# Mixture of experts on 35 tiles of chosen tokens instead of all tokens through all experts, in a Flamingo block on one core

## The chip, the core and the metric

The kernel runs on one core of one Trainium2 chip. The metric is the device time of one launch in microseconds (us), the median of several runs. The engines are TensorE (PE; PEld is its weight load), VectorE (DVE), ScalarE (ACT), GpSimd (POOL) and SyncE (SP), which issues nearly all transfers between DRAM and on-chip memory.

## What is computed

x has 8 blocks of 128 tokens, D = 256 values each (1,024 tokens); ctx has the same shape. Two layers, each attention and then a feed-forward part, each part read through a layernorm and added back through a tanh gate. Layer 0: an attention over channels and a gated FFN of 768 with fp8 weights. Layer 1: attention of 16 heads over all tokens of ctx, with q, k, v and the probabilities rounded to integers, and then the part that the change is about, a mixture of 12 experts (`K` = 3 for a token, hidden size 640):

```python
logits = einsum('bsh,he->bse', x, Wr) + br
probs = softmax(logits); top_vals, top_idx = top_k(probs, K)
ew = softmax(top_vals)
for e in range(E):                      # E = 12, K = 3
    sel = top_idx == e; mask = sel.any(axis=-1); cnt = sel.sum()
    w_e = sum(where(sel, ew, 0.0)) / maximum(cnt, 1)
    h = relu(x @ w1[e] + b1[e])         # 256 -> 640
    h = h @ w2[e] + b2[e]               # 640 -> 256
    out = out + mask[..., None] * (w_e * h)
pooled = out.mean(axis=1)
phi = sigmoid(relu(pooled @ Wp1 + bp1) @ Wp2 + bp2)
return out * (1.0 - (phi > 0.7)[:, :, None] * 0.8)
```

An expert's output counts only for the tokens that chose it: 3 x 1,024 = 3,072 pairs of token and expert of 12 x 1,024. The weight w_e is one number per expert, a mean over all tokens.

## The kernel before

It is written engine by engine: each engine has its own program, its instructions run in the order written, and semaphores tie the engines together. Precise products use two f16 halves of each operand (high, and the low rest, after scaling) and three matmuls per pair: high x high, high x low, low x high (`split_mm`, L570 to L579).

**Attention.** After a setup of some 128 us, all earlier stages run as one pipeline in `body(b, ...)`: block b goes through the 16 heads s of layer 1's attention, while steps of later blocks (layer 0's attention, whose u*z matmuls are L647, its FFN L666, queries, layernorms) are set between the heads at fixed s. POOL, PE, ACT and DVE loop over b = 1 to 4 and have the other blocks unrolled. A head is a chain over the engines: PE scores (L702), DVE row maximum (L1341), POOL the bias of the exponent (L501), ACT exp (L1083), POOL rounding to 255 steps (L492, written one head later), PE transposes (L713), ACT or DVE moves them (L1078, L1348), PE product with v (L721). POOL's order in a head: the bias of head s, then the rounding of the head before.

**Experts.** SP loads an expert's two weight matrices (`load_expert`, L431 and L433; 640 KB each, f32) into one of two buffers when the buffer's last expert has been split. POOL splits it (`split_expert`, L553 to L557: two operations scale all 1,280 columns of a matrix, one subtracts), after PE is done with the expert that used that buffer. PE runs `hidden` (for each 512 tokens and each of 5 column tiles of 128, six matmuls of 512 columns) and `outputs` (for each block 15 matmuls of 256 columns). ACT applies relu and bias (L1192), DVE splits the hidden values (`split_hidden`, L1647 and L1649) and adds each block's output times the token's coefficient (`add_outputs`, L1655). The coefficient is zero for a token that did not choose the expert, so every expert sees every token.

**Router.** After the last block PE forms the logits; DVE finds the three largest (L1592, `max_index` behind it), forms softmaxes, the 0/1 mask and w_e (L1597 to L1627) while PE already works on the first expert. At the end PE sums over the tokens (L1001), DVE scales the sums (L1702), the gate phi is formed, DVE writes the output (L1714) and SP stores 8 blocks of 128 KB (L450). L1043 and L1050 are two of ACT's moves from PSUM in earlier stages, 512 and 128 wide; L418 is a load of attention weights in the setup; L600 is register arithmetic in PE's loop; L1464 a small scaling of constants by DVE.

Of the kernel before, what the change touches and what calls it, by code (L numbers as in the profile page):

```python
# [24 lines left out]
def flamingo_gated_two_layers(  # L25
# [23 lines left out]
    with ExitStack() as stack:  # L49
# [25 lines left out]
        scratch = sb("scratch", [P, 9600])  # L75


        stage = sb("stage", [P, 2 * KC * F + FT * D])
        xs = sb("xs", [P, NB, D])
        cs_flat = sb("cs_flat", [P, NB * D])  # L80
        cs = view(cs_flat, 0, [P, NB, D])
# [11 lines left out]
        brs = sb("brs", [P, E])  # L93
# [9 lines left out]
        b1e = [sb(f"b1e{i}", [P, IT]) for i in range(2)]  # L103
        wattn_flat = sb("wattn_flat", [P, KC * 4 * D])
        wattn = view(wattn_flat, 0, [P, KC, 4 * D])
        wah = sb("wah", [P, KC, 4 * D], F16)
        wal = sb("wal", [P, KC, 4 * D], F16)
# [4 lines left out]
        wffn16_flat = sb("wffn16_flat", [P, NF // 2])  # L112
        wffn16 = view(wffn16_flat, 0, [P, NF], F16)
# [29 lines left out]
        kT_flat = sb("kT_flat", [P, NPAIR * T // 2])  # L143
        kT = view(kT_flat, 0, [P, NPAIR, T], BF16)
# [6 lines left out]
        vint = sb("vint", [P, NB, D], BF16)  # L151
# [5 lines left out]
        xn = [sb(f"xn{k}", [P, D]) for k in range(4)]  # L157

        csb = sb("csb", [P, D])
        qh = sb("qh", [P, D], F16)  # L160
        ql = sb("ql", [P, D], F16)
        qmh = sb("qmh", [P, HA, D], F16)
        qml = sb("qml", [P, HA, D], F16)
        kh = sb("kh", [P, D], F16)
        kl = sb("kl", [P, D], F16)
        vT = sb("vT", [P, KC, 2, P])
        msb = sb("msb", [P, 2, P])
        mT = sb("mT", [P, 2 * P], BF16)
        pA = view(stage, 0, [P, NJ, 2, KC, D])
        rz = sb("rz", [P, D])  # L170
        uz = sb("uz", [P, D])

        xh = sb("xh", [P, KC, P], F16)
        xl = sb("xl", [P, KC, P], F16)
        xqh = sb("xqh", [P, KC, P], F16)
        xql = sb("xql", [P, KC, P], F16)
        th = sb("th", [P, FT, P])
        fa = sb("fa", [P, FT, P])
        fh = sb("fh", [P, FT, P], F16)
        fl = sb("fl", [P, FT, P], F16)  # L180
        yb = sb("yb", [P, D])

        qf = sb("qf", [P, D])
# [4 lines left out]
        qst = sb("qst", [P, H, 64], BF16)  # L188
        qT = sb("qT", [P, NPAIR, 2, P], BF16)
# [6 lines left out]
        ex_flat = sb("ex_flat", [P, IT * T // 2])  # L196
        ex = view(ex_flat, 0, [P, NE, T])
        p16 = sb("p16", [P, NP, T], F16)
        pT = sb("pT", [P, 2, NB, P], BF16)
        on = sb("on", [P, D])  # L200
        oh = sb("oh", [P, KC, P], F16)
        ol = sb("ol", [P, KC, P], F16)
# [16 lines left out]
        eq = sb("eq", [P, NB, E])  # L219
        wq_ = sb("wq_", [P, NB, E])  # L220
        rw = sb("rw", [P, NB, 2 * E])
        cnt = sb("cnt", [P, E])
        we = sb("we", [P, E])
        coef = sb("coef", [P, NB, E])
        coef_s = sb("coef_s", [P, NB, E])
        cT = view(scratch, 8192, [P, T])[0:E, :]
        acc = view(scratch, 0, [P, NB, D])
        w1f = [view(wattn_flat, 0, [P, KC, I]), view(kT_flat, 0, [P, KC, I])]
        w2f = [view(cs_flat, 0, [P, IT, D]), view(kT_flat, KC * I * 4, [P, IT, D])]
        WB = KC * I * 2  # L230
        w1h = [view(scratch, 16384 + i * WB, [P, KC, I], F16) for i in range(2)]
        w1l = [view(scratch, 16384 + (2 + i) * WB, [P, KC, I], F16) for i in range(2)]
        w2h = [view(scratch, 16384 + (4 + i) * WB, [P, IT, D], F16) for i in range(2)]
        w2l = [view(scratch, 16384 + (6 + i) * WB, [P, IT, D], F16) for i in range(2)]
        TW = 512
# [777 lines left out]
        def _(act):  # L1013
# [181 lines left out]
            with act.Fori(0, E // 2) as e2:  # L1195
                for par in range(2):
                    expert(2 * e2 + par, par)
# [548 lines left out]
```

## Time and profile before

| | before |
|---|---|
| runs | 963.55, 965.56 and 973.16 us, median 965.56 |
| profiled execution | span 965.3 us |
| busy PE, PEld, DVE, ACT, POOL | 758.0, 502.7, 688.0, 462.3, 377.1 us |
| share of the span | 79%, 52%, 71%, 48%, 39% |
| stages | setup to 128, attention to 569, last block's tail to 587, experts to 951, end to 965 us |
| attention's 441 us | busy PE 330.3, DVE 337.5, ACT 339.2, POOL 219.7 |
| chain that ended last | PE 44%, DVE 19%, DVE's queue 12%, ACT 11%, issue 8%, POOL 4% |

A busy time is the sum over an engine's instructions in the profiled execution; the stages run from one engine's first row of a kind to the next kind's. The granted clock (PEclk) is a share of TensorE's full speed: 1.00 is 2.4 GHz, 0.50 is 1.2 GHz; in a stretch with both it is the mean.

### The profile page before, as it was taken

The numbers are of one execution on the slowest core, as the hardware profiler recorded it, in microseconds if no ns is written. First come the engines' busy times: TensorE is split into PE (matmuls) and PEld (weight loads), VectorE is DVE, ScalarE is ACT, GpSimd is POOL, SyncE is SP. The second block draws the span as 40 slices with busy tenths as digits, with TensorE's granted clock in tenths as the row PEclk, the third lists the DMA queues.
The fourth block names the chain that finished last, engine by engine and source line by source line (L and its number), as shares of the span: only waits on it lengthen the run. The fifth ranks groups of instructions, "written<-read, shape, count | busy, mean of one in ns | idle before, by whom it ended". The sixth has DMA issues, their size and how long they took to land.

```text
span 965.3 us, 17960 instructions
## 1 busy us (share of the span) xinstructions
PE 758.0 (79%) x6589; PEld 502.7 (52%) x6647; DVE 688.0 (71%) x1170; ACT 462.3 (48%) x728; POOL 377.1 (39%) x497
## 2 busy tenths in 40 slices
PE   1964858869688696886966656999999999999996
PEld 1543435545455454554544432656666556666565
DVE  5577377787877878778677647576778877678853
ACT  2332255877768777687788961121212221212220
POOL 4003053553736436355345574044224444233400
PEclk9975789899988998889997976899999999999997
DMA  7000000000000000010000013010111110110001
GB/s 258 1 1 1 1 1 1 2 1 2 0 0 0 0 0 0 0 55 1 2 2 1 1 55 110 1 55 1 56 55 54 54 41 13 54 54 0 0 0 43
DMA packets 18669, 23.61 MB, mean 24 GB/s; under 512 B 1898, under 2 KB 14785, under 8 KB 18625
## 3 DMA queue, kind: packets, MB, share of 16 engines
q1 hardware_dynamic: 18625, 23.01, 7.2%
q8 instruction: 29, 0.48, 0.2%
q14 instruction: 15, 0.12, 0.0%
HBM read 21.96 MB, written 1.05 MB: 24 GB/s over the span
## 4 chain that ended last, share of the span: by engine, by line
PE 44%; DVE 19%; DVEq 12%; ACT 11%; issue 8%; POOL 4%; SPq 1%; DMA 0%; POOLq 0%; ACTq 0%
DVEq L1648 10%; PE tbank L579 10%; PE mbank L579 5%; PE slot L579 5%; ACT ex_flat L1083 4%; PE obank L579 4%; DVE nmx L1341 3%; ACT pT L1078 2%; PE tbank L713 2%; PE tbank L666 2%; DVE msb L1274 2%; PE tbank L632 2%; PE tbank L635 2%; PE slot L702 2%; DVE stage L1649 2%
## 5 line engine op out<-in xcount | busy, mean ns | idle before, releaser
L1192 ACT ACTIVATE wffn_flat<-slot,b1e 128x512 f32<-128x512 f32 x120 | 82.1, 687 | 259.6 <-PE slot L579 209.3
L1341 DVE TENSOR_REDUCE nmx<-slot 128x1 f32<-128x1024 f32 x128 | 156.1, 1220 | 44.5 <-PE slot L702 43.5
L1083 ACT ACTIVATE ex_flat<-slot,nb,qsc 128x1024 f32<-128x1024 f32 x128 | 154.8, 1209 | 15.4 <-POOL nb L501 14.2
L579 PE MATMUL slot<-cth,scratch 128*128 128x512 f16 x480 | 148.0, 386 | 4.0 <-ACT wffn_flat L1192 4.0
L1078 ACT ACTIVATE pT<-tbank 128x1024 bf16<-128x1024 f16 x120 | 123.3, 1028 | 53.6 <-PE tbank L713 52.9
L492 POOL TENSOR_SCALAR p<-ex_flat 128x1024 f16<-128x1024 f32 x128 | 134.6, 1052 | 13.9 <-ACT ex_flat L1083 3.1
L1649 DVE TENSOR_TENSOR stage<-wffn_flat,ex_flat 128x512 f16<-128x512 f32 x120 | 114.5, 954 | 8.9
L579 PE MATMUL tbank<-scratch,ex_flat 128*128 128x256 f16 x480 | 91.9, 296 | 19.4 <-DVE stage L1649 19.4
L713 PE MATMUL tbank<-identh,p 128*128 128x128 f16 x1024 | 87.8, 235 | 15.1 <-ACT pT L1078 13.1
L501 POOL TENSOR_TENSOR nb<-nmx,qsc 128x1 f32<-128x1 f32 x128 | 25.5, 199 | 180.1 <-DVE nmx L1341 147.7
L1647 DVE CAST ex_flat<-wffn_flat 128x512 f16<-128x512 f32 x120 | 88.5, 738 | 8.4 <-ACT wffn_flat L1192 7.7
L579 PE MATMUL slot<-ctl,scratch 128*128 128x512 f16 x240 | 92.5, 385 | 0.0
L713 PEld LDWEIGHTS tbank<-identh,p 128*128 128x128 f16 x1024 | 71.7, 106 | 35.3 <-issue 15.9
L702 PE MATMUL slot<-kT_flat,qT 128*128 128x512 bf16 x198 | 68.9, 406 | 19.2 <-ACT ex_flat L1083 11.8
L579 PEld LDWEIGHTS slot<-cth,scratch 128*128 128x128 f16 x480 | 47.7, 99 | 61.7 <-ACT wffn_flat L1192 4.5
L579 PE MATMUL tbank<-scratch,stage 128*128 128x256 f16 x240 | 71.2, 297 | 0.0
L579 PEld LDWEIGHTS tbank<-scratch,ex_flat 128*128 128x128 f16 x480 | 50.1, 106 | 34.5 <-issue 22.5
L476 POOL TENSOR_TENSOR rstd<-ve,neg_half 128x1 f32<-128x1 f32 x32 | 17.5, 547 | 121.9 <-DVE ve L1243 121.5
L553 POOL TENSOR_SCALAR scratch<-kT_flat 128x1280 f16<-128x1280 f32 x12 | 15.9, 1326 | 90.9 <-PE mbank L579 90.9
L553 POOL TENSOR_SCALAR scratch<-wattn_flat 128x1280 f16<-128x1280 f32 x6 | 7.5, 1257 | 109.8 <-PE mbank L579 109.7
L1043 ACT ACTIVATE stage<-tbank 128x512 f32<-128x512 f32 x54 | 32.2, 597 | 31.2 <-PE tbank L635 30.7
L721 PE MATMUL obank<-vint,pT 128*128 128x16 bf16 x1024 | 45.6, 171 | 0.9 <-ACT pT L1078 0.9
(298 smaller groups left out, 1579.3 us busy)
## 6 DMA issues: line engine op xcount, KB each, us to landing
kT_flat<-in_L_ffn_w_dram SPq DMA_DIRECT2D x12, 640.0 KB, 4.7
wattn_flat<-in_L_ffn_w_dram SPq DMA_DIRECT2D x6, 640.0 KB, 4.0
cs_flat<-in_L_ffn_w_dram SPq DMA_DIRECT2D x6, 640.0 KB, 5.3
cs_flat<-in_ctx_dram SPq DMA_DIRECT2D x1, 1024.0 KB, 5.6
xs<-in_x_dram SPq DMA_DIRECT2D x1, 1024.0 KB, 8.2
out_dram<-scratch SPq DMA_DIRECT2D x8, 128.0 KB, 1.8
stage<-in_L_ffn_gate_w_dram SPq DMA_DIRECT2D x1, 768.0 KB, 5.6
stage<-in_L_ffn_up_w_dram SPq DMA_DIRECT2D x1, 768.0 KB, 7.2
```

What stands on the lines that cost most here:

```text
L492: nc.gpsimd.tensor_scalar(p16[:, h % NP, :], ex[:, h % NE, :], 255.0, OFF16, ALU.mult, ALU.add).then_inc(p_rounded, 1)
L579: last = mm(dst, lhs, rhs, start=first, stop=(k == n - 1 and lhs is al[k]))
L702: last = mm(slot[s % 2][:, t * 512:(t + 1) * 512], qT[:, s // 2, s % 2, :], kT[:, s // 2, t * 512:(t + 1) * 512], start=True, stop=True)
L713: last = nc.tensor.transpose(pb16[:, c, :], p16[:, h % NP, c * P:(c + 1) * P], identh[:, :])
L721: last = mm(obank[:, h * HD:(h + 1) * HD], pT[:, h % 2, c, :], vint[:, c, h * HD:(h + 1) * HD], start=(c == 0), stop=(c == NB - 1))
L1078: fn(pT[:, h % 2, :, :].rearrange("p c t -> p (c t)"), pbank[:, :].bitcast(F16), ACT.Copy, bias=-OFF16).then_inc(pT_by_act, 1)
L1083: fn(ex[:, s % NE, :], slot[s % 2][:, :], ACT.Exp, scale=qsc[:, s:s + 1], bias=nb[:, s:s + 1], accum_out=sm[:, s:s + 1]).then_inc(exp_read ...
L1192: fn(hf[:, (par * G1 + n) % HF_BUFS, :], bank, ACT.Relu, scale=HUP / UP2, bias=b1e[par][:, i:i + 1]).then_inc(h_relu, 1)
L1341: nc.vector.tensor_reduce(nmx[:, s:s + 1], slot[s % 2][:, :], op=ALU.max, axis=AX.X, negate=True).then_inc(negmax_ready, 1)
L1647: nc.vector.tensor_copy(hh[:, i, tok], src)
L1648: dve.drain()
L1649: tt(hl[:, i, tok], src, hh[:, i, tok], ALU.subtract).then_inc(h_split, 1)
```

## The change

Each token's three chosen experts are turned into a list on the chip. The 3,072 pairs are sorted by expert into tiles of 128: tile t < 12 holds the first 128 pairs of expert t, and tiles 12 to 34 hold what is left, expert by expert; 35 tiles always run, whatever is in them. Rows of unused slots are a row of zeros.

- **Weights.** The two-buffer scheme is replaced by an arena that holds all 24 halves ("half" h: one matrix of one expert) as f16 high and low. A half is loaded raw (640 KB) and split in place by POOL in four steps. SP loads halves 0 to 5 after the setup, 6 to 12 after the last u*z matmuls, 13 and 14 after the last FFN, the rest when attention's buffers, over which the arena lies, come free. POOL splits a step ahead of a head: two halves in each of b = 1, 2, 3 (s = 6 to 13), four in each of b = 6, 7; 14 and 15 after attention, 16 to 23 beside the first tiles. POOL's loop over b is unrolled.
- **Rows.** When a block's normed tokens are ready, DVE splits them to f16 (`split_rows`) and SP stores them to DRAM (`store_rows`).
- **Table.** After the logits, DVE and PE work out each pair's rank in its expert (matmuls with a triangular matrix), its tile and lane, and from them lists of token rows and result rows per tile; then the softmaxes and w_e.
- **Tiles.** POOL gathers a tile's 128 rows of 1 KB from DRAM by an indirect DMA, four tiles ahead; PE transposes them, ACT moves them, PE multiplies with the expert's w1 (30 matmuls, 128 columns), ACT relu, DVE splits, PE multiplies with w2 (15 matmuls, 256 columns), DVE scales with w_e and POOL scatters 128 rows of 1 KB to a DRAM buffer of three terms per token, each scatter after the one before has landed. From tile 12 on the weights' address comes from a register (`pe.value_load`).
- **End.** SP loads the three terms of each block (384 KB) when the last scatter has landed; DVE adds them and coefficient x b2; then the pooling, the gate and the stores as before.

The diff, cut to its core (order: SP, POOL, PE, ACT, DVE):

```diff
+            def store_rows(b):
+                sp.wait_ge(rows_ready, b + 1)
+                sp.dma_start(xdram[b * P:(b + 1) * P, :], xr[:, :]).then_inc(rows_stored, 16)
...
+            for h in range(6):
+                load_half(h, in_w[0])
+            for b in range(5):
+                store_rows(b)
+
+            sp.wait_ge(uz_filled, NB)
+            for h in range(6, 13):
+                load_half(h, in_w[1])
+            sp.wait_ge(down_filled, NB)
+            for h in range(13, 15):
+                load_half(h, in_w[2])
+            store_rows(5)
+            store_rows(6)
...
+            for i in range(4):
+                sp.wait_ge(y_sent[i], 16 * ((NTILE - i + 3) // 4))
...
+            def split_half(h, step):
...
+                    elif h == 6:
+                        pool.wait_ge(in_w[1], 16 * 7)
...
+                    nc.gpsimd.tensor_scalar(hi, raw, UP, 0.0, ALU.mult, ALU.add)
+                elif step == 1:
+                    nc.gpsimd.tensor_scalar(raw, raw, UP, 0.0, ALU.mult, ALU.add)
+                elif step == 2:
+                    pool.drain()
+                    nc.gpsimd.tensor_tensor(lo[:, 0:I], raw[:, 0:I], hi[:, 0:I], ALU.subtract)
+                else:
+                    nc.gpsimd.tensor_tensor(lo[:, I:], raw[:, I:], hi[:, I:], ALU.subtract).then_inc(w_split, 1)
...
                 for s in range(H):
+                    ahead(b, s)
...
+            for n in range(NTILE):
+                if n < 8:
+                    for step in range(4):
+                        split_half(16 + n, step)
+                if n + 4 < NTILE:
+                    gather(n + 4)
+                scatter(n)
...
+                if t < E:
+                    return arena16[:, t * ESTR + base:t * ESTR + base + n]
+                return arena16[:, bass.ds(offset[t] + base, n)]
...
+                if t >= E:
+                    offset[t] = pe.value_load(etab[0:1, t - E:t - E + 1], min_val=0, max_val=(E - 1) * ESTR)
...
+            for t in range(NTILE):
+                hidden(t)
+                if t + 2 < NTILE:
+                    turn_rows(t + 2)
+                if t >= 1:
+                    outputs(t - 1)
...
+            for t in range(NTILE):
+                relu(t)
+                if t + 2 < NTILE:
+                    place_rows(t + 2)
...
+                dve.wait_ge(rows_stored, 16 * (n + 1))
+                ts(xr[:, 0:D], xn[3][:, :], UP, None, ALU.mult)
...
+            for n in range(NBJ):
+                ts(lane[:, n, :], iota_p[:, :], rlo[:, n:n + 1], None, ALU.is_equal)
...
+            for t in range(NTILE):
+                split_hidden(t)
+                if t >= 1:
+                    scale_output(t - 1)
+                if t == 3:
+                    bias_of_tiles()
```

## Rows read from the trace of the kernel before

**Rows 1.** Table of stretches: us; busy PE, PEld, DVE, ACT, POOL; PEclk, DMA share, GB/s.
```profile
587.00:951.30 364.30, 338.16 (x2200) 222.97 (x2198) 263.88 (x413) 82.64 (x122) 117.09 (x63) 0.95 0.10 33
```
**Rows 2.** Waits, 587 to 951.3: total us, times, longest.
```profile
POOL scratch L553 <- PE mbank L579: 200.6, 10, 42.3
```
**Rows 3.** Timeline, attention: start us, duration us, engine, line, operation [wait <- releaser].
```profile
477.93 1.93 PE L647 MATMUL mbank<-stage,vT 128*32 128x256 f32 x32
...
487.84 0.19 POOL L501 TENSOR_TENSOR nb<-nmx,qsc 128x1 f32<-128x1 f32 x1 [0.82 <-DVE qsc L1377]
...
532.56 0.19 POOL L501 TENSOR_TENSOR nb<-nmx,qsc 128x1 f32<-128x1 f32 x1 [1.48 <-DVE qsc L1377]
532.84 1.05 POOL L492 TENSOR_SCALAR p<-ex_flat 128x1024 f16<-128x1024 f32 x1
```
**Rows 4.** Table of stretches, the second expert's load.
```profile
581.00:586.00 5.00, 1.18 (x20) 0.79 (x21) 2.35 (x5) 0.38 (x1) 4.19 (x4) 0.50 0.78 265
```
**Rows 5.** Groups, POOL's splitting: xcount | busy us, mean ns | idle before, releaser.
```profile
L557 POOL TENSOR_TENSOR scratch<-kT_flat,scratch 128x1280 f16<-128x1280 f32 x6 | 17.9, 2986 | 0.0
L554 POOL TENSOR_SCALAR kT_flat<-kT_flat 128x1280 f32<-128x1280 f32 x12 | 17.3, 1439 | 0.0
L553 POOL TENSOR_SCALAR scratch<-kT_flat 128x1280 f16<-128x1280 f32 x12 | 15.9, 1326 | 90.9 <-PE mbank L579 90.9
```
**Rows 6.** One line: count, min/median/max ns, first to last start.
```profile
L501 POOL TENSOR_TENSOR nb<-nmx,qsc x128: 188/190/431, 130.6 to 566.7; 128x1 f32<-128x1 f32 x128
```
**Rows 7.** Timeline, DVE in the router.
```profile
592.56 0.66 DVE L1592 MAX8 t<-lg 128x8 f32<-128x12 f32 x8
594.53 0.24 DVE L1597 TENSOR_TENSOR dl<-lg,t 128x96 f32<-128x96 f32 x1
...
595.24 0.25 DVE L1603 TENSOR_REDUCE es<-el 128x8 f32<-128x96 f32 x1
...
596.10 0.18 DVE L1609 TENSOR_TENSOR dp<-pj 128x24 f32<-128x24 f32 x1
```
**Rows 8.** Groups, one 128-wide DVE operation of the setup.
```profile
L1464 DVE TENSOR_SCALAR wp2b<-onesf,wp2c 128x128 f32<-128x128 f32 x1 | 0.3, 277 | 0.0
```
**Rows 9.** One line each, DVE's split of hidden values.
```profile
L1647 DVE CAST ex_flat<-wffn_flat x120: 412/420/2836, 600.6 to 938.3; 128x512 f16<-128x512 f32 x120
L1649 DVE TENSOR_TENSOR stage<-wffn_flat,ex_flat x120: 691/692/2958, 601.1 to 938.8; 128x512 f16<-128x512 f32 x120
```
**Rows 10.** Table of stretches, line L666 alone: PE, PEld, PEclk, DMA share, GB/s.
```profile
190.60:192.30 1.70, 1.69 (x16) 1.66 (x16) 0.50 0.00 0
194.38:195.27 0.89, 0.88 (x16) 0.89 (x16) 1.00 0.00 0
```
**Rows 11.** The same table, line L579 alone.
```profile
881.72:884.75 3.03, 3.03 (x30) 2.72 (x28) 1.00 0.00 0
```
**Rows 12.** Groups, two of ACT's moves from PSUM.
```profile
L1043 ACT ACTIVATE stage<-tbank 128x512 f32<-128x512 f32 x54 | 32.2, 597 | 31.2 <-PE tbank L635 30.7
L1050 ACT ACTIVATE th<-tbank,half_gs 128x128 f32<-128x128 f32 x46 | 14.5, 368 | 8.5 <-PE tbank L666 8.4
```
**Rows 13.** Timeline, DVE at the end.
```profile
950.80 0.48 DVE L1655 SCALAR_TENSOR_TENSOR scratch<-mbank,coef_s,scratch 128x256 f32<-128x256 f32 x1 [1.15 <-PE mbank L579]
955.62 0.17 DVE L1702 TENSOR_SCALAR poolT<-mbank 128x16 f32<-128x16 f32 x1 [4.33 <-PE mbank L1001]
```
**Rows 14.** One line, PE's queue, register operations.
```profile
L600 PEldq FUSED_REGOPS  x4: 37/37/37, 200.0 to 378.5; - x4
```
**Rows 15.** One line each, SP's queue, DMA issues.
```profile
L431 SPq DMA_DIRECT2D kT_flat<-in_L_ffn_w_dram x6: 367/373/373, 565.4 to 850.1; - x6
L418 SPq DMA_DIRECT2D wattn_flat<-in_L_xattn_Wkv_dram x1: 1392/1392/1392, 1.9 to 1.9; - x1
```
**Rows 16.** Timeline, POOL's first instruction.
```profile
0.34 0.10 POOL L1732 MEMSET const-uint8-127<- 128x1 uint8 x1
```
**Rows 17.** DMA issues of the page: count, KB each, median us to landing.
```profile
out_dram<-scratch SPq DMA_DIRECT2D x8, 128.0 KB, 1.8
```

More of the change, by code:

```diff
@@ L223, in flamingo_gated_two_layers @@
+        gap = sb("gap", [P, E])
         we = sb("we", [P, E])
         coef = sb("coef", [P, NB, E])
[L225 to L235, printed above, removed]
-        NTH = T // TW
-        hf = view(wffn16_flat, 0, [P, 4, TW])
-        hh = view(ex_flat, 0, [P, IT, T], F16)
-        hl = view(stage, 0, [P, IT, T], F16)
+        empty = sb("empty", [P, NTILE])
+        gidf = sb("gidf", [P, NTILE])
@@ L538, in _ @@
             body(0, True, True, True, True)
-            with pool.Fori(1, NB - 3) as b:
+            for b in range(1, NB - 3):
                 body(b, False, True, True, True)
@@ L560, in _, with gather @@
-            split_expert(0, 0, 0)
-            root(NB - 1, 3)
-            split_expert(1, 0, 1)
-            with pool.Fori(1, E // 2) as e2:
-                for par in range(2):
-                    split_expert(2 * e2 + par, e2, par)
+            def gather(t):
+                if t >= 4:
+                    pool.wait_ge(xg_turned, t - 3)
+                nc.gpsimd.indirect_dma_start(
+                    out=xg[:, t % 4, :], out_offset=None, in_=xdram,
+                    in_offset=bass.IndirectOffsetOnAxis(ap=gidx[:, t:t + 1], axis=0)).then_inc(xg_in[t % 4], 16)
@@ L568, in _ @@
+            for step in range(4):
+                split_half(15, step)
+            pool.wait_ge(index_ready, 1)
+            pool.wait_ge(rows_stored, 16 * (NB + 1))
+            for t in range(4):
+                gather(t)
+            for n in range(NTILE):
+                if n < 8:
+                    for step in range(4):
+                        split_half(16 + n, step)
+                if n + 4 < NTILE:
+                    gather(n + 4)
+                scatter(n)
         @block.tensor
@@ new lines, in _ @@
+            chosen = obank[:, 0:NB * E].rearrange("p (b e) -> p b e", e=E)
+            mm(chosen, ltri[:, :], selh[:, :, :], start=True, stop=False)
+            for b in range(NB - 1):
+                rest = NB - 1 - b
+                last = mm(chosen[:, b + 1:, :], onesh[:, :], selh[:, b:b + 1, :].to_broadcast([P, rest, E]),
+                          start=False, stop=(b == NB - 2))
+            last.then_inc(ranks_filled, 1)
+            for b in range(NB):
+                last = mm(tbank[1][:, 0:E], onesh[:, :], selh[:, b, :], start=(b == 0), stop=(b == NB - 1))
@@ new lines, in _ @@
+            last.then_inc(counts_filled, 1)
+            pe.wait_ge(slots_ready, 1)
+            for n in range(NBJ):
+                last = mm(tbank[0][:, 0:2 * NTILE], lane[:, n, :], tile_of[:, n // TOPK, n % TOPK, :],
+                          start=(n == 0), stop=(n == NBJ - 1))
+            last.then_inc(table_filled, 1)
+            pe.wait_ge(weights_ready, 1)
+            for b in range(NB):
+                last = mm(mbank[:, 128:128 + E], onesf[:, :], rw[:, b, :], start=(b == 0), stop=(b == NB - 1))
@@ L1421, in body @@
                         low_moe(t)
+                    if s == 14 and not first:
+                        dve.drain()
+                        split_rows(t)
                     if s == 12 and more:
```

664 lines of the change are left out of this document (428 added, 236 removed).

## The prediction

> **What bounds the kernel now.** I read the table of stages first, then the waits of the expert stage, then single lines. From 587.0 to 951.3 us, the twelve experts, TensorE (PE) is busy 338.16 of 364.30 us at a granted clock of 0.95 [rows 1]: that stage is bound by the amount of matmul. GpSimd (POOL), which splits each expert's weights into two f16 halves, waits 200.6 us there for PE [rows 2], so it has room. Before that lies attention, with its 16 heads for each of 8 blocks b (I write b=6 for the seventh); there no engine is full, and a loop of short steps from engine to engine sets the pace. The profiled span is 965.3 us and the median of the runs 965.56, so I carry 965.3 and add nothing.
>
> **The change, part by part.** All experts see all tokens now: 12 x 8 = 96 tiles of 128 tokens. After it there are 35 tiles, always all 35. What that costs and saves I take in order of time.
>
> *Attention: a new wait.* POOL does 14 of the 24 weight halves inside attention, 2 each in b=1, 2, 3 and 4 each in b=6, 7, one quarter step ahead of each head. The first step of b=6 waits for all seven loads of halves 6 to 12. SP issues these only after the last u*z matmuls of b=5 (they start at 477.93 and take 1.93, so 479.9) and after the row store of b=4, which DVE readies two heads later, about 482.6 [rows 3]. Seven loads of 640 KB (655,360 bytes) are 4.59 MB; the nearest stretch of weight loading moved 265 GB/s [rows 4], so 17.3 us, and they land at about 501. POOL comes to that wait just ahead of b=6's first head, which now starts at 487.84 [rows 3], say 487. Behind the wait in POOL's order stand the head's bias and the rounding of the head before; ACT's exp waits for them, and with it everything. I put +14 on the path.
>
> *Attention: POOL's own work.* One half costs 1.33 + 1.44 + 2.99 = 5.76 us [rows 5], 1.44 a step. In b=7 POOL's turn for one head becomes 0.19 + 1.05 [rows 3] + 1.44 + about 0.2 of handing over = 2.9 us; now b=7 takes from 532.56 to 566.7 for 15 intervals [rows 3, 6], 2.28 each. 16 x 0.6 gives +10. b=6 takes 44.72/16 = 2.80 a head [rows 3], so only +4 for heads that were quicker than the mean. In b=1 to 3 the 24 steps cost between nothing and 24 x 1.44 = 35 us; a head lasts longer there and POOL idles between its steps, so I take +4. The two row-splitting operations a block on DVE: +2. In all +34, and +1.5 where the last row split meets POOL's half 15 after attention: the logits are ready at 587.0 + 35.5 = 622.5. The waits that splitting rows puts on DVE (the row store before has landed) and SP's stores queued among the loads end long before they are needed.
>
> *Router, now in front of all expert work.* Before, PE started the first expert at once; afterwards nothing can run until the tile table exists. Maxima and indices take 1.97 us (592.56 to 594.53) and a dependent small DVE step 0.29 (three in 0.86, 595.24 to 596.10) [rows 7]. To the selection: 1.97 + 6 x 0.29 plus wider operands = 3.9. Eight small matmuls on PE and back, 1.0. Then some 16 small steps (4.6), four 288 wide (1.8), 24 lane masks at 0.277 (6.6, [rows 8]) and three 840 wide at 0.69 x 840/512 (3.4, [rows 9]), less what is not dependent: 15.8. Table matmuls 24 x 0.107 at the half clock (a 128-column matmul starts every 1.70/16 = 0.106 us at 0.50 and every 0.89/16 = 0.056 at 1.00 [rows 10]) and back, 2.8; last steps 0.9. Indices at +24.4. Before the first token transposes PE also waits for the weights' softmax (3.8) and its sums (1.7), then transposes and copies (1.5): the first tile's matmuls at +31.4, while the gathers fly.
>
> *A tile on PE.* 30 matmuls of 128 columns, 15 of 256 and 4 transposes: 34 x 0.056 + 15 x 0.101 (3.03/30 [rows 11]; it mixes in a shift of a row, so 0.109) = 3.5 us, against 96 tiles that the 338 us busy make 3.5 each. So matmul time falls by nearly 35/96, if nothing else binds. ACT needs 5 x 0.37 + 0.60 = 2.45 [rows 12]; DVE 0.42 x 1.25 + 0.69 x 1.25 + 0.48 and gaps, 2.1 [rows 9, 13]. Neither binds. The 23 tiles with the expert in a register need about 45 register operations of 0.037 on PE's sequencer [rows 14], 1.7 us, partly ahead of the array; a load of the register is not in this trace (from nothing to 1 us).
>
> *An indirect DMA* is not in this trace either. Issue: below, 0.37 us, above, 128 rows at POOL's smallest instruction, 0.10, is 12.8 us; it is a DMA issue, so I take the slow one of SP, 1.39 [rows 15, 16]. Landing: 1.8 us for 128 KB [rows 17]. The scatter waits for the one before to land: 3.2 us a tile, below PE. Two issues are 2.8 of POOL. But what shortens one engine can hold another: beside POOL's splitting DVE's cast took up to 2.84 instead of 0.42 us and its subtraction 2.96 instead of 0.69 [rows 9]. The Trainium skill, "SBUF — State Buffer", section "SBUF: two separate sides", calls that port an exclusive lock and says that such DVE operations also keep POOL from writing DMA descriptors. The rows show the first half, no run here the second; by it each issue could be held for one DVE operation, and 23 tiles would end at most 2 x 0.69 x 23 = 32 us later.
>
> *Tiles 0 to 11: POOL binds.* Eight halves are split between gathers, each in the order split, gather, scatter: 5.76 + 2 x 1.39 = 8.54 us a turn, more than a tile takes. From the indices: four gathers, one split, one gather (+37), scatter 0 once tile 0 is through (+43), seven turns (59.8): the twelfth tile's rows land at about +104 and it is through at +110.
>
> *Tiles 12 to 34.* 23 x 4.5 = 103.5: 3.5 of PE and 1.0 of register work and handing over. End of tiles +213.5.
>
> *Tail.* Now 14.5 us from the last accumulation at 950.80 to the end, 9.7 of it from the pooling step at 955.62 [rows 13]. New: last scatter 3.2, SP's first load 2.95 (0.37 to issue, and 2.6 for 384 KB to land where 128 KB take 1.8 [rows 17]), eight blocks of DVE additions (three operations, 1.6 a block) 12.8, last matmuls 0.6, then the same 9.7: 29.3.
>
> Sum: 622.5 + 213.5 + 29.3 = **865 us**, 10% faster. The weights cross once before and after, so traffic neither gains nor costs, apart from the rows and terms counted above.
>
> **Rivals.** (1) *PE handover, half clock*: within 4 us of attention the same matmuls ran at a clock of 0.50 and of 1.00 [rows 10]; if tiles run at the lower, 34 x 0.106 + 15 x 0.218 = 6.9 us, plus 0.3: 23 x 2.7 more, **927 us**. Against: a PE that is late is busy, and the clock was 0.95 in the expert stage. (2) *The indirect DMA's issue becomes the bound, and the change is slower.* POOL must issue 70. With splitting (46 us), router (24.4) and tail (28) fixed, 622.5 + 24.4 + 46 + 28 + 70 x i reaches 965 at i = 3.5 us. If POOL works row by row at 0.10 each, i = 12.8 and the time is **1,617 us**. For: POOL's two-input work already costs twice its one-input work [rows 5]; against: no row shows a DMA issue beyond 1.39. The Trainium skill, "GPSIMD Engine Reference", section "Performance pitfalls for Q7 kernels", names about 102 cycles for each small read that is not batched, one per gather index being its example; an estimate from that page at its 1.2 GHz is 10.9 us an issue and about 1,484 us. No row shows such an instruction. (3) *The cover is good*: POOL's steps fit into attention's idle time and only the load wait of 14 stays, and tiles run at PE's 3.6: **824 us**. Against: b=7 has no idle time for 1.44.
>
> **How the numbers follow.** Forecast 0.68 (its own range 835 to 905), rival 1 0.14, rival 2 0.08, rival 3 0.06, a mixture of 1 and 2 between 945 and 985 0.04. The range 820 to 930 leaves out rival 2, the mixture and the ends of the rest, under 0.2. What a measurement can tell here is about 1%: faster than that 0.89, within it 0.02, slower 0.09.
>
> **What would show it.** Right: a gap of some 14 us on POOL and ACT at the start of b=6, b=7 at 2.9 us a head; about 31 us between logits and first tile; tiles 4 to 11 some 8.5 us apart with POOL full; then 4 to 5 us; 29 us from the last tile to the end. Wrong: POOL's indirect DMA rows above 3 us, late tiles 7 us apart with PE at 0.50, or no gap at b=6.

## The result

The changed kernel takes 893.27 us (median of 889.93 to 895.86, 4 runs) where the one before took 967.3 in the same comparison: a ratio of 0.923 [0.920, 0.926], 7.7% faster. The forecast was 865, with a range of 820 to 930. The profiled execution of after is the 889.93 one, with a span of 887.8 us; all stages below come from it.

**The stages.** This table of stretches of after has the columns of [rows 1]. The stretches are b=6, b=7 up to its last bias, the router from logits to indices, seven of the eight turns of POOL beside the first tiles, the late tiles, and the end.

```profile
508.79:563.02 54.23, 35.21 (x343) 23.28 (x344) 38.70 (x59) 39.50 (x61) 42.90 (x51) 0.72 0.08 28
563.02:604.92 41.90, 29.84 (x283) 18.58 (x282) 25.82 (x28) 34.37 (x49) 38.83 (x46) 0.66 0.03 6
623.80:644.20 20.40, 2.34 (x40) 2.09 (x40) 16.70 (x85) 0.30 (x1) 0.77 (x1) 0.50 0.00 1
660.87:731.18 70.31, 38.05 (x354) 31.36 (x351) 26.90 (x41) 15.25 (x47) 54.33 (x42) 0.78 0.08 25
748.13:857.17 109.04, 102.14 (x1062) 80.38 (x1060) 44.84 (x110) 42.79 (x130) 40.13 (x41) 1.00 0.17 51
860.00:887.80 27.80, 13.57 (x54) 11.74 (x54) 13.22 (x37) 0.54 (x2) 0.97 (x1) 0.56 0.48 156
```

Where [rows 1] had one stretch with TensorE full, there are now four with four different limits: in the router DVE does nearly all the work (16.70 of 20.40 us), beside the first tiles POOL does (54.33 of 70.31, and the rest is gaps in its own queue), in the late tiles PE is full again (102.14 of 109.04, at a clock of 1.00), and the end has the largest DMA share, 0.48. In b=7 POOL is busy 38.83 of 41.90 us.

**The start of b=6**, POOL's timeline; L604 is the first step of a half, L628 the bias (L501 before):

```profile
494.40 1.04 POOL L584 TENSOR_SCALAR arena<-arena 128x1024 f16<-128x1024 f32 x1
507.57 1.26 POOL L604 TENSOR_SCALAR arena<-arena 128x1280 f16<-128x1280 f32 x1 [12.12 <-DMA arena<-in_L_ffn_w_dram]
508.79 0.19 POOL L628 TENSOR_TENSOR nb<-nmx,qsc 128x1 f32<-128x1 f32 x1
```

**The router**, DVE's timeline: logits, the 24 lane masks (one row stands for all 24), the last index.

```profile
623.81 0.26 DVE L1788 SCALAR_TENSOR_TENSOR lg<-mbank,brb 128x96 f32<-128x96 f32 x1 [1.54 <-PE mbank L718]
...
633.79 4.79 DVE L1857 TENSOR_SCALAR late<-iota_p,rlo 128x128 f16<-128x128 f32 x24
...
644.10 0.19 DVE L1876 SCALAR_TENSOR_TENSOR sidx<-tbank,gidf 128x35 uint32<-128x35 f32 x1
```

**One turn of POOL beside the tiles**, its timeline (tiles, gathers and scatters are counted from 0): scatter 3, the four steps of half 20, gather 8, scatter 4, and the next turn's first step:

```profile
692.33 1.17 POOL L684 DMA_INDIRECT moe_terms<-late,sidx  x1 [0.30 <-issue]
695.17 1.26 POOL L604 TENSOR_SCALAR arena<-arena 128x1280 f16<-128x1280 f32 x1 [1.68 <-issue]
696.40 1.25 POOL L606 TENSOR_SCALAR arena<-arena 128x1280 f32<-128x1280 f32 x1
697.80 1.40 POOL L609 TENSOR_TENSOR arena<-arena 128x640 f16<-128x640 f32 x1
699.15 1.40 POOL L611 TENSOR_TENSOR arena<-arena 128x640 f16<-128x640 f32 x1
700.70 1.11 POOL L676 DMA_INDIRECT late<-moe_rows,gidx  x1 [0.15 <-issue]
702.12 1.16 POOL L684 DMA_INDIRECT moe_terms<-late,sidx  x1 [0.30 <-issue]
704.95 1.26 POOL L604 TENSOR_SCALAR arena<-arena 128x1280 f16<-128x1280 f32 x1 [1.67 <-issue]
```

From 695.17 to 704.95 are 9.78 us, and 1.7 of them lie behind a scatter, where POOL has something to do and doesn't do it. All 35 gathers and all 35 scatters in one line each (min, median, max in ns):

```profile
L676 POOL DMA_INDIRECT late<-moe_rows,gidx x35: 946/970/1207, 644.6 to 839.0; - x35
...
L684 POOL DMA_INDIRECT moe_terms<-late,sidx x35: 969/987/1166, 660.9 to 860.3; - x35
```

PE's waits from 665 to 740 us (us in total, times, longest) name the gathers:

```profile
PE tbank L1102 <- DMA late<-moe_rows,gidx: 33.8, 7, 7.2
```

### The profile page after: what moved, and what is told of

It reads as the page before. It is cut to its first block, busy times and chain, and to the rows that moved or that the text cites. A ratio compares the mean times of both kernels' runs of the same rounds, so it can differ in the third digit from the quotient of the medians.

```text
span 887.8 us, 17431 instructions
## 1 busy us (share of the span) xinstructions
PE 621.1 (70%) x6242; PEld 434.2 (49%) x6242; DVE 557.5 (63%) x1086; ACT 452.9 (51%) x820; POOL 444.2 (50%) x596
## 4 chain that ended last, share of the span: by engine, by line
PE 35%; DVE 20%; issue 14%; POOL 10%; POOLq 5%; ACT 5%; DMA 5%; DVEq 2%; SPq 2%; ACTq 0%
DVE nmx L1537 4%; PE slot L1129 4%; POOL arena L584 3%; POOLq L603 3%; PE tbank L851 3%; PE tbank L804 2%; PE slot L840 2%; DVE late L1470 2%; POOLq L608 2%; PE slot L1131 2%; PE tbank L770 2%; PE tbank L773 2%; ACT arena L1254 2%; PE slot L1130 2%; PE mbank L812 1%
## 5 line engine op out<-in xcount | busy, mean ns | idle before, releaser
L1254 ACT ACTIVATE arena<-slot,nb,qsc 128x1024 f32<-128x1024 f32 x128 | 154.4, 1206 | 51.3 <-POOL nb L628 50.5
L1249 ACT ACTIVATE late<-tbank 128x1024 bf16<-128x1024 f16 x120 | 122.8, 1024 | 50.2 <-PE tbank L851 49.2
L584 POOL TENSOR_SCALAR arena<-arena 128x1024 f16<-128x1024 f32 x128 | 134.6, 1052 | 11.5 <-ACT arena L1254 0.4
L840 PE MATMUL slot<-arena,late 128*128 128x512 bf16 x256 | 89.7, 437 | 26.7 <-ACT arena L1254 26.3
L851 PE MATMUL tbank<-identh,arena 128*128 128x128 f16 x1024 | 92.8, 243 | 11.9 <-ACT late L1249 11.5
L851 PEld LDWEIGHTS tbank<-identh,arena 128*128 128x128 f16 x1024 | 75.4, 110 | 35.2 <-issue 23.1
L628 POOL TENSOR_TENSOR nb<-nmx,qsc 128x1 f32<-128x1 f32 x128 | 25.9, 202 | 124.0 <-DVE nmx L1537 101.1
L1129 PE MATMUL slot<-late,arena 128*128 128x128 f16 x350 | 76.5, 232 | 5.2 <-issue 5.1
L1131 PE MATMUL slot<-late,arena 128*128 128x128 f16 x350 | 76.0, 232 | 0.0
L1130 PE MATMUL slot<-late,arena 128*128 128x128 f16 x350 | 74.5, 227 | 0.0
L576 POOL TENSOR_SCALAR arena<-late,hmask 128x256 f16<-128x256 f16 x128 | 65.6, 528 | 9.8 <-DVE late L1464 6.3
L859 PE MATMUL obank<-late 128*128 128x16 bf16 x1024 | 46.5, 172 | 0.9 <-ACT late L1249 0.9
L604 POOL TENSOR_SCALAR arena<-arena 128x1280 f16<-128x1280 f32 x24 | 30.3, 1262 | 28.9 <-issue 16.8
L859 PEld LDWEIGHTS obank<-late 128*128 128x128 bf16 x1024 | 42.8, 101 | 1.0 <-ACT late L1249 1.0
```

Of the source, the lines that this page charges most:

```text
L576: nc.gpsimd.tensor_scalar(dst[:, u, :], src[:, :], hmask[:, u:u + 1], 0.0, ALU.mult, ALU.add).then_inc(done, 1)
L584: nc.gpsimd.tensor_scalar(p16[:, h % NP, :], ex[:, h % NE, :], 255.0, OFF16, ALU.mult, ALU.add).then_inc(p_rounded, 1)
L840: last = mm(slot[s % 2][:, t * 512:(t + 1) * 512], qT[:, s // 2, s % 2, :], kT[:, s // 2, t * 512:(t + 1) * 512], start=True, stop=True)
L851: last = nc.tensor.transpose(pb16[:, c, :], p16[:, h % NP, c * P:(c + 1) * P], identh[:, :])
L859: last = mm(obank[:, h * HD:(h + 1) * HD], pT[:, h % 2, c, :], vint[:, c, h * HD:(h + 1) * HD], start=(c == 0), stop=(c == NB - 1))
L1129: mm(dst, wh_, xt[:, t % 3, k, :], start=(k == 0), stop=False)
```

## The experiments

Each is an edit of the changed kernel (893.27 us, 0.923), unless it says otherwise; `...` marks what a cut of code leaves out. Ratios are against the kernel before, with 95% intervals. Where runs of different comparisons differ by less than their intervals, the reading rests on the trace.

**Own semaphores for halves 6 to 12.**

```diff
-                load_half(h, in_w[1])
+                load_half(h, in_w[h - 3])
...
-                    elif h == 6:
-                        pool.wait_ge(in_w[1], 16 * 7)
+                    elif 6 <= h < 13:
+                        pool.wait_ge(in_w[h - 3], 16)
...
-                        pool.wait_ge(in_w[h - 12], 16)
+                        pool.wait_ge(in_w[h - 12], 32 if h <= 21 else 16)
```

The last two lines only follow from it: halves 15 to 21 use the same semaphores a second time.

> Each of halves 6 to 12 gets a semaphore of its own, so POOL's first step of b=6 waits for one load instead of seven. Theory (the wait for seven loads is a stall of attention's chain): seven loads took 16.2 us from 491.4 to 507.6 us, so the first lands about 3 us after its issue, at 495, where POOL arrives at 495.4. The 12.1 us gap in front of POOL's first step of b=6 goes to under 1, and the time falls by about 12, to some 881. Rival (the stall is absorbed later, because b=6 is bound by side work that piles up behind it): the gap goes but b=6 gets longer by as much, and the time falls by less than 4.

881.26 us, 0.913 [0.910, 0.917]: 12 us by the medians, 9 by the ratios. POOL's timeline at the start of b=6:

```profile
495.19 1.26 POOL L604 TENSOR_SCALAR arena<-arena 128x1280 f16<-128x1280 f32 x1 [0.35 <-DMA arena<-in_L_ffn_w_dram]
496.56 0.19 POOL L628 TENSOR_TENSOR nb<-nmx,qsc 128x1 f32<-128x1 f32 x1
```

The gap of 12.12 is 0.35, and b=6 did not grow (52.7 us, from the first biases at 496.56 and 549.24). From the first bias of b=5 (434.65) to that of b=6 it takes 61.9 us instead of 73.5. The stall was the wait for seven loads, and it was on the path.

**Three halves split in the router's idle time.**

```diff
+            for h in range(15, 19):
+                for step in range(4):
+                    split_half(h, step)
...
-                if n < 8:
+                if n < 5:
                     for step in range(4):
-                        split_half(16 + n, step)
+                        split_half(19 + n, step)
```

> Halves 16, 17 and 18 are split right after half 15, while POOL waits 20.0 us for the index table; five turns with a split are left beside the tiles instead of eight. Theory (tiles 4 to 11 are paced by POOL's turns of 9.7 us against 3.65 us for a tile on TensorE at full clock): three turns fall from 9.7 to 3.65, the time falls by 15 to 21, to about 875. Rival (POOL's splitting slows the DVE steps of the router, as it does where one cast takes 0.83 instead of 0.41 us and one multiplication 1.48 instead of 0.44 beside POOL's work): the router's 20.4 us get longer by 8 or more and the time falls by less than 10.

881.14 us, 0.913 [0.909, 0.917]; 12 us by the medians and 9 by the ratios, so nearer the rival. Both mechanisms are there: logits at 624.76 and the last index at 654.54 make a router of 29.8 us instead of 20.3, and scatter 11 still comes 115.3 us after the logits (740.11) instead of 124.3 (748.13). So the turns gave back some 18 us and the router took 9.5.

**The late tiles with fixed addresses.**

```diff
-                if t < E:
-                    return arena16[:, t * ESTR + base:t * ESTR + base + n]
+                if t >= 0:
+                    return arena16[:, (t % E) * ESTR + base:(t % E) * ESTR + base + n]
...
-                if t >= E:
-                    offset[t] = pe.value_load(etab[0:1, t - E:t - E + 1], min_val=0, max_val=(E - 1) * ESTR)
```

> Tiles 12 to 34 take the weights of expert (tile number modulo 12) at a fixed address and no register is loaded; their products are therefore those of another expert than the tokens chose. Theory (a late tile's 4.93 us are 3.65 of matmuls and 1.3 of register work on TensorE's queue): each of the 23 tiles falls to about 3.65, as tiles 10 and 11 already took, and the time falls by 27 to 30, to about 864. Rival 1 (a late tile is paced by the scatter or the DVE handover): tiles stay above 4.5 and the time falls by less than 10. Rival 2 (the forecast's share of 1.0 us for both is right and the rest is the matmuls): the time falls by 12 to 23.

872.21 us, 0.902 [0.898, 0.907], 21 us. This kernel leaves out the choice of the expert for the late tiles. Scatters 11 to 33 now lie 3.86 us apart (752.53 to 837.48 for 22 of them) instead of 4.96 (748.13 to 857.17). So the register costs 1.1 us a tile, by itself a little more than the 1.0 that the forecast had for register work and handing over together, and the rest takes 3.9, not 3.5. The fall is that of rival 2.

**The drain moved from behind the scatter to behind the split.**

```diff
-                    pool.drain()
+                    if h <= 15:
+                        pool.drain()
                     nc.gpsimd.tensor_scalar(hi, raw, UP, 0.0, ALU.mult, ALU.add)
...
                     nc.gpsimd.tensor_tensor(lo[:, I:], raw[:, I:], hi[:, I:], ALU.subtract).then_inc(w_split, 1)
+                    if h >= 15:
+                        pool.drain()
```

> The drain ahead of a half's first step, which stands right behind the scatter of the turn before, is moved to the end of the split, ahead of the gather. Theory (the 1.68 us gap between a scatter's row and the next split is the drain waiting for the indirect DMA's work behind its row, while arithmetic could start): the gap closes, each of eight turns falls from 9.7 to about 8.1, and the time falls by 10 to 14. Rival (the indirect DMA occupies POOL itself for 1.7 us longer than its row shows): the gap stays, whatever the drain, and the time does not move by more than 2.

887.46 us, 0.920 [0.916, 0.924]: not told apart from 0.923 by time. One turn in POOL's timeline:

```profile
693.01 1.37 POOL L687 DMA_INDIRECT moe_terms<-late,sidx  x1 [0.30 <-issue]
694.40 1.28 POOL L605 TENSOR_SCALAR arena<-arena 128x1280 f16<-128x1280 f32 x1
...
697.23 1.40 POOL L610 TENSOR_TENSOR arena<-arena 128x640 f16<-128x640 f32 x1 [0.32 <-issue]
...
700.77 1.25 POOL L679 DMA_INDIRECT late<-moe_rows,gidx  x1 [0.77 <-issue]
702.32 1.00 POOL L687 DMA_INDIRECT moe_terms<-late,sidx  x1 [0.30 <-issue]
703.35 1.28 POOL L605 TENSOR_SCALAR arena<-arena 128x1280 f16<-128x1280 f32 x1
```

The gap behind the scatter is gone (694.40 follows 694.38), so it was the drain, and POOL was free. But 0.62 us came back ahead of the gather and 0.17 ahead of the subtraction; the turn fell from 9.78 to 8.95, half of what I expected.

**The gather ahead of the split.**

```diff
+                if n + 4 < NTILE:
+                    gather(n + 4)
                 if n < 8:
...
-                if n + 4 < NTILE:
-                    gather(n + 4)
                 scatter(n)
```

> In POOL's turn the gather of tile n+4 goes ahead of the split of half 16+n instead of behind it. Theory (TensorE takes the rows of tile t+2 before it multiplies out tile t-1, so three tiles queue up behind each gather, and after the last gather beside a split, at 729.9 us, four tiles still take 17 us): each gather comes some 5.6 us earlier in its turn, the turns keep 9.7 us, tiles 8 to 11 run closer behind the splits, and the time falls by 5 to 9. Rival (only the length of POOL's turns counts, and what follows the last split is the same work): less than 2 of change.

895.0 us, 0.924 [0.922, 0.926]: nothing gained. The theory missed that now gather 12, not 11, stands behind the last split: it is issued at 741.74, and in PE's order the output product of tile 9 stands behind its transposes.

**All remaining halves ahead of the index wait.**

```diff
-            for step in range(4):
-                split_half(15, step)
+            for h in range(15, 24):
+                for step in range(4):
+                    split_half(h, step)
...
-                if n < 8:
-                    for step in range(4):
-                        split_half(16 + n, step)
```

> All halves from 15 on are split right after attention, before the wait for the index table; no split is left beside the tiles. Theory (beside the tiles a split costs a turn of 9.7 us, alone 5.4 us, and the router leaves POOL idle for 20.0 us): POOL is through at 624.6 + 8 x 5.4 = 668, the index table is ready before that although the router is slowed, and twelve tiles of 3.65 us follow: the twelfth scatter is issued at about 717 instead of 748, and the time falls by 25 to 33, to about 863. Rival (DVE is held for up to one POOL instruction of 1.25 us at each short step, above all at the 24 lane masks, which the run with three early splits did not have beside POOL): the router takes over 50 us instead of 20.4, and the time falls by less than 15.

878.57 us, 0.906 [0.903, 0.909]: 15 us, the rival's bound. The lane masks beside POOL's splits, here, and alone, in the changed kernel:

```profile
L1855 DVE TENSOR_SCALAR late<-iota_p,rlo x24: 273/1310/1434, 647.7 to 667.6; 128x128 f16<-128x128 f32 x24
```

```profile
L1857 DVE TENSOR_SCALAR late<-iota_p,rlo x24: 281/281/283, 633.8 to 638.3; 128x128 f16<-128x128 f32 x24
```

A mask that takes 0.281 us alone takes 1.31 beside POOL's instructions of 1.25 to 1.4. The router lasts 50.7 us (626.94 to 677.63). In this run, where no split stands beside the tiles, one scatter took 3.23 us, beside one DVE operation; DVE's timeline, then POOL's:

```profile
700.52 2.71 DVE L1924 TENSOR_TENSOR late<-eqd,b1s 128x1380 f32<-128x1380 f32 x1
```

```profile
700.89 3.23 POOL L684 DMA_INDIRECT moe_terms<-late,sidx  x1 [1.31 <-DVE late L1942]
```

**No splitting in b=6 and b=7.**

```diff
-                if b in (6, 7):
-                    split_half(AHEAD[b] + s // 4, s % 4)
...
-            for step in range(4):
-                split_half(14, step)
-            root(NB - 1, 3)
+            for h in range(6, 15):
+                for step in range(4):
+                    split_half(h, step)
+                if h == 6:
+                    root(NB - 1, 3)
```

> POOL splits nothing inside b=6 and b=7; halves 6 to 13 are split after attention, ahead of 14 and 15. Theory (all that b=6 and b=7 lost beyond the 6.4 us of the blocks before is POOL's: the wait for loads and the steps between bias and rounding): POOL's last bias of attention comes at 573 instead of 604.9; POOL then splits until about 632, and the time falls by some 12, to about 881. Rival (part of the loss comes from the row splits on DVE, the stores, or a lower granted clock that stays): the last bias comes later than 578.

892.01 us, 0.921 [0.919, 0.923]. The last bias comes at 577.24 instead of 604.92: 27.7 us of attention were POOL's (13.5 of them the wait for the loads), close to the 32 of the theory, and the rival's 578 was missed by 0.8. The table of stretches for b=6 and b=7 here:

```profile
497.10:542.06 44.96, 30.17 (x372) 21.71 (x378) 35.34 (x61) 39.22 (x62) 22.04 (x34) 0.90 0.32 110
542.06:577.20 35.14, 22.73 (x279) 15.17 (x280) 24.23 (x28) 33.39 (x50) 19.15 (x31) 0.90 0.01 4
```

The time did not follow: the same splits now stand beside the router, logits at 596.13 and first gather at 647.28 instead of 644.59.

**Own semaphores, all early, and ScalarE scales.**

The first two parts are edits shown above; new is:

```diff
+                    elif h > 15:
+                        pool.wait_ge(in_w[1], h - 15)
...
-                    nc.gpsimd.tensor_scalar(hi, raw, UP, 0.0, ALU.mult, ALU.add)
+                    nc.gpsimd.tensor_scalar(hi, raw, UP if h <= 15 else 1.0, 0.0, ALU.mult, ALU.add)
+                elif step == 1 and h > 15:
+                    pass
...
+            for h in range(16, 24):
+                act.wait_ge(in_w[h - 12], 32 if h <= 21 else 16)
+                raw = arena[:, (h + 1) * HALF // 4:(h + 2) * HALF // 4]
+                fn(raw, raw, ACT.Copy, scale=UP).then_inc(in_w[1], 1)
```

> Three edits together: own semaphores for halves 6 to 12; all halves from 15 on split before the index wait; and ScalarE, idle in the router, scales the raw halves 16 to 23, so that POOL has three steps for each instead of four. Theory (12 to 14 from the load wait, 25 to 33 from the splits taken out of the turns, 1.25 us less for each of eight halves on POOL's chain): 42 to 55 faster, 838 to 851. Rival (the router is held by POOL's work and becomes the bound): POOL's three steps end before the index table, and the time falls by 25 to 40.

859.48 us, 0.886 [0.883, 0.890]: 34 us, the rival. POOL's last split ends at 650.6, the index comes at 658.41.

**The same with the 24 lane masks in one operation.**

```diff
-            for n in range(NBJ):
-                ts(lane[:, n, :], iota_p[:, :], rlo[:, n:n + 1], None, ALU.is_equal)
+            tt(lane[:, :, :], iota_p[:, :].unsqueeze(1).to_broadcast([P, NBJ, P]),
+               rlo[:, :].unsqueeze(2).to_broadcast([P, NBJ, P]), ALU.is_equal)
```

> The kernel of the run before with all early splits, ScalarE's scaling and own semaphores, and in addition the 24 lane masks as one DVE operation of 24 x 128 elements. Theory (a DVE step is held once, at its start, until POOL's running instruction ends, so 24 small steps pay 24 times; they took 21.2 us beside POOL's splits against 4.8 alone): one operation takes about 3.8 (from 1.03 us for 840 elements) and at most one hold, the index table is ready before POOL's last split ends, and the first gather comes at that end, 8 us earlier; the time falls by 6 to 9, from 859 to about 852. Rival (what is held is the bandwidth, not the start): the one operation takes 16 or more beside POOL and the first gather moves by less than 3.

855.15 us, 0.885 [0.880, 0.891]; the time is not told apart from the run before, the trace is:

```profile
636.30 3.35 DVE L1862 TENSOR_TENSOR late<-iota_p,rlo 128x3072 f16<-128x3072 f32 x1
...
648.50 0.18 DVE L1882 SCALAR_TENSOR_TENSOR sidx<-tbank,gidf 128x35 uint32<-128x35 f32 x1
```

All masks take 3.35 us beside the splits, against 13.84 in the run before. The index (36.3 us after the logits at 612.23) is now ahead of POOL's last split, and the first gather at 653.05 comes right behind that. It is 40.8 us behind the logits where the run before had 44.0, so 3.1 us were gained and not 8: POOL's subtraction at 636.50 was held in turn (4.40 us instead of 1.40), and its splits end 40.6 us after the logits instead of 35.7.

**The register loaded ahead** (the changed kernel again).

```diff
-                if t >= E:
+                if t >= NTILE:
                     offset[t] = pe.value_load(etab[0:1, t - E:t - E + 1], min_val=0, max_val=(E - 1) * ESTR)
...
+                    if i == 2 and E <= t + 2 < NTILE:
+                        offset[t + 2] = pe.value_load(etab[0:1, t + 2 - E:t + 3 - E], min_val=0,
+                                                      max_val=(E - 1) * ESTR)
```

> The register of tile t is loaded inside the output product of tile t-2 instead of at the head of its own hidden product; nothing else changes against the changed kernel. Theory (the 0.47 to 0.57 us in which no weights are loaded between an output product and the next hidden product are the register's load of 0.30 and its check of 0.17, and the other 0.9 of the 1.3 us lost per late tile are the address steps inside the hidden product): a late tile falls from 4.93 to about 4.5 and the time by 8 to 11. Rival (TensorE's queue stops the array wherever the load stands): less than 2.

890.47 us, 0.922 [0.916, 0.927], not told apart from 0.923: the rival. PE's timeline in an output product of a late tile:

```profile
780.48 0.27 PE L1153 MATMUL obank<-arena,late 128*128 x1
781.13 0.28 PE L1151 MATMUL obank<-arena,late 128*128 x1 [0.38 <-issue]
```

The gap moved with the load into the output product; late tiles lie 4.84 us apart (749.5 to 855.94).

**Output product ahead of the transposes.**

```diff
                 hidden(t)
-                if t + 2 < NTILE:
-                    turn_rows(t + 2)
                 if t >= 1:
                     outputs(t - 1)
+                if t + 2 < NTILE:
+                    turn_rows(t + 2)
```

> On TensorE the output product of tile t-1 goes ahead of the transposes of tile t+2; nothing else changes against the changed kernel. Theory (outputs 8 to 11 wait behind the transposes that wait for gather 11, so the last turn with a split leaves four output products and two hidden ones to do): one output product, 1.8 to 3.3 us, leaves that queue; from the row of gather 11 to that of scatter 11 it takes about 15.5 us instead of 18.3 and the time falls by 2 to 4. Rival (the transposed rows reach the next hidden product later and every tile pays): late tiles take over 5.2 instead of 4.93 us and the time rises by 5 or more.

890.76 us, 0.922 [0.917, 0.927], not told apart by time. From the row of gather 11 (730.20) to scatter 11 (746.76) it takes 16.6 us instead of 18.3, 1.7 of the 2.8 that I expected, and late tiles keep 4.9.

**Best version**: the lane-mask run plus half 15 ahead of the last layernorm's step and the order just tried.

```diff
-            for step in range(4):
-                split_half(14, step)
+            for h in (14, 15):
+                for step in range(4):
+                    split_half(h, step)
             root(NB - 1, 3)
-            for h in range(15, 24):
+            for h in range(16, 24):
```

> The kernel of the run before with the lane masks in one operation, and in addition half 15 split ahead of POOL's step in the last layernorm, where POOL idles 5.1 us, and TensorE's output product of tile t-1 ahead of the transposes of tile t+2. Theory (from the last layernorm on, POOL's chain of splits ends last before the first gather): POOL's last split ends about 5 us earlier, the index table, ready 36 us after the logits, becomes the bound, and the first gather comes about 4 us earlier after the logits than the 40.8 us of the run before; with up to 1.7 from the order the time falls by 3 to 6, to about 850. Rival (half 15's load or split delays the layernorm's step on POOL, and with it the logits): the logits come later by what the gather gains, and the time stays at 855.

848.14 us, 0.879 [0.875, 0.883], against 0.923 for the changed kernel; from the lane-mask run's 0.885 [0.880, 0.891] the intervals do not tell it apart. The first gather comes 39.5 us after the logits (609.66 to 649.17), not 37: POOL's splits still end last, because one of them was held in its turn. POOL's timeline beside DVE's one big mask operation:

```profile
632.62 4.40 POOL L613 TENSOR_TENSOR arena<-arena 128x640 f16<-128x640 f32 x1
636.98 2.18 POOL L615 TENSOR_TENSOR arena<-arena 128x640 f16<-128x640 f32 x1
```

```profile
632.42 3.35 DVE L1863 TENSOR_TENSOR late<-iota_p,rlo 128x3072 f16<-128x3072 f32 x1
635.84 2.07 DVE L1867 TENSOR_TENSOR late<-iota_p,tau 128x840 f32<-128x840 f32 x1
```

## Why the prediction was right, and where it was not

The verdict and the mechanism held: matmul work fell, POOL set the pace of the first tiles, TensorE that of the late ones. The sum was 22.5 us short of the span. By its steps:

- **The load wait.** Forecast +14; the first bias of b=6 came 73.5 us after that of b=5 where it was 59.0: +14.6. The edit with own semaphores took 11.6 of them off. Right.
- **POOL's steps.** b=1 to 3: forecast +4, measured +4.6 (heads' first biases at 191.1 and 374.86, before at 189.62 and 368.75). b=6 and b=7 were missed in opposite directions: forecast +4 and +10, measured +9.5 (54.23 against 44.72) and +7.8 (41.90 against 34.14). The stretches of the kernel before, from first bias to first bias and to the last:

```profile
487.84:532.56 44.72, 31.25 (x372) 22.43 (x378) 33.93 (x59) 39.11 (x62) 22.05 (x34) 0.86 0.01 1
532.56:566.70 34.14, 22.48 (x279) 15.26 (x280) 22.86 (x26) 32.40 (x50) 19.15 (x31) 0.90 0.02 2
```

  In b=6 "only +4 for heads that were quicker than the mean" was the step that failed: the seven heads that had been quicker than 2.80 us grew by 6.1 in all and the nine slower ones by 3.4, so a POOL step lengthens slow heads too, though less. In b=7 a head took 2.79, not 2.9: a split step lasts 1.25 to 1.40, not 1.44. PE's granted clock in b=6 fell from 0.86 to 0.72 and in b=7 from 0.90 to 0.66, though b=7 shows about as many matmuls (283 and 279); without POOL's steps it is 0.90 in both. What of the 9.5 and the 7.8 is the clock and what the order stays open. Sum at the last bias: +38.2, forecast 34. From there to the logits 18.9 us passed where the forecast had 21.8, so it is two misses of opposite sign, and luck, that leave only +1.3 at the logits.
- **Router.** Forecast +24.4 to the indices, measured 20.4; first tile's matmuls forecast +31.4, at 652.3 measured +28.5. The list was right in kind and too dear in size: the masks took 4.79, not 6.6.
- **Tiles 0 to 11**: forecast 85.6 us from the indices, measured 103.8, the largest miss, in two places. "8.54 us a turn" was 9.7 to 12.0, seven of them 70.3 us (660.87 to 731.18) instead of 59.8: the two DMA issues cost less than the 1.39 each that I took (1.0 to 1.2 and gaps of 0.15 and 0.30), but the drain behind the scatter cost 1.7, which no row of before could show and my sum did not bound. And after the last of these turns 17.0 us passed to scatter 11 where the forecast had 7: PE turns the rows of tile t+2 ahead of the output product of t-1, so four output products stood behind gather 11. The order edit took one of them out and 1.7 us with it.
- **Tiles 12 to 34**: forecast 4.5 each, measured 4.93 to 4.96, +7 in all. With fixed addresses they take 3.86, so the register's 1.1 alone fills the 1.0 that was to hold the handing over too, and 3.5 for the rest was 0.4 too small: in the run with fixed addresses the matmuls of a tile follow one another in 3.6, and now and then PE waits for a gather (from 787.64 to 788.57, for one). The register's load (0.30 us, median of 23) lies within the forecast's 0 to 1. The hidden product of a late tile takes 2.8 us (797.45 to 800.25) where tile 11's took 1.84 (739.76 to 741.60); those of tiles 12 and 13, ahead of which the output products still had fixed addresses, took 1.95 and 2.02. That points to PE's queue, which falls behind the array once every product has its addresses from the register; the load moved ahead, which gained nothing, fits that, and no run took it apart further.
- **Tail**: forecast 29.3, measured 29.3 (858.5 to 887.8).

The sum: +1.3 at the logits (623.8), -4.0 in the router, +18.2, +6.9: 865.3 becomes 887.7. The median of the runs is 3.3 us above the profiled run's 889.93.

**The rivals.** The half clock did not come: the late tiles ran at 1.00, and where the clock was 0.78, beside POOL's turns, PE was not what the turn waited for. The indirect DMA did not become the bound: its longest issue in the changed kernel is 1.21 us, below the break-even of 3.5. The estimate of 10.9 us an issue was worked out from the Trainium skill, "GPSIMD Engine Reference", section "Performance pitfalls for Q7 kernels", which speaks of small reads and not of an indirect DMA; the trace disagrees by a factor of ten, and the measurement decides. The third rival, good cover with only 14 in attention, fell with b=6 and b=7, where POOL's steps cost 17.3 us.

**The shared port.** DVE's and POOL's instructions hold one another: 24 masks took 1.31 us each in the median instead of 0.281, and beside one operation of 3072 a POOL subtraction took 4.40 instead of 1.40. The Trainium skill, "SBUF — State Buffer", section "Terms", calls the shared port pair exclusive and held for the full instruction; the rows of the best version agree with that and not with a shared bandwidth, as the subtraction ends 1.25 us behind the mask operation (637.02 and 635.77). Its section "SBUF: two separate sides" adds that DVE work in a two-port mode, which it gives to casts and not to operations on two tensors, also keeps POOL from writing descriptors. In the changed kernel no issue took over 1.21 us. But in the five runs in which a scatter fell beside DVE's operation of 1380 elements on two tensors, that scatter took 3.0 to 3.2 us and ended 0.9 behind the operation, as the rows at 700.52 and 700.89 show; in the changed kernel a split step stood there and took 3.81. So an issue can be held, here once in a run, and by an operation outside those modes; which part of the issue waited no run shows.

**Where the rest of the gain went.** Splitting is 130 us of POOL (24 x 5.4), and every place for it costs something: in b=6 and b=7, with the wait for the loads, 27.7 us of attention, in the router up to 30 us of DVE steps, beside the tiles turns of 9.8. The best version moves 8 x 1.25 = 10 us of it to ScalarE, idle there, and lets DVE pay once for its masks instead of 24 times.

## What to carry to other kernels

Work put on an "idle" engine needs a place where its neighbours are idle too: beside a chain of short DVE steps a GpSimd instruction can be paid once per step (24 masks at 1.31 us here), and one wide DVE step (3.35 us) was cheaper than the 24, though it held GpSimd in turn. Give each load the semaphore of its own consumer; one wait for seven loads held POOL for 12 us here. An in-order engine that takes the next input ahead of the last output ties output to input: count what stands behind the late arrival, not only the arrival.

## What had not been expected of the hardware

A drain directly behind an indirect DMA took 1.7 us, with arithmetic free to start in that time (694.40 behind 694.38 without it). A register load on TensorE's queue cost its array time in both places that were tried: in the middle of the output product it left a gap of 0.38 us there. Issuing an indirect DMA of 128 rows took 0.95 to 1.21 us in the changed kernel, and 3.0 to 3.2 for one scatter that fell beside a long DVE operation.
